# A reordered first step and first pair in a two-stage LoRA block: T2 third, N4 fourth, and the second tile's transposes later

### What does this kernel compute?

```python
def lora_linear(x, W, A, B, idx):                  # per sequence: its adapter idx[b] of 8, rank 16
    return x @ W + (x @ A[idx]) @ B[idx]

gate = lora_linear(x, Wg, Ag, Bg, idx)             # x: 64 sequences x 64 tokens x 512
up   = lora_linear(x, Wu, Au, Bu, idx)             # 512 -> 2048
h    = silu(gate) * up
x    = x + lora_linear(h, Wd, Ad, Bd, idx)         # 2048 -> 512
out  = x + einsum('bct,bcd->bdt', x, weights[idx]) # a 64x64 matrix for each sequence
```

### Which lines change?

- First step: all four x blocks of group 0 are loaded through SyncE's queue, in a row, where two went through ScalarE's; the fourth quad's A rows are gathered by GpSimd instead of SyncE. The quads get banks of their own (the third shares none with the first any more; the fourth shares with the first), a second mask tile `t_f_odd` for odd quads, and masks 1 and 3 come ahead of splits. ScalarE's `copy_p1(1)` waits for three masks instead of four and stands ahead of the fourth split. `NT4` is made earlier. One of seven warm-up matmuls goes.
- Stage two: the third product is HS2 (with T2) and the fourth H22 (with N4), where it was the other way round.
- First pair: h of the second product is loaded ahead of N4, h of the fifth ahead of T3; h of the second product is split ahead of N4; T3 is split two products earlier.
- Pairs after the first: `turn` of the second tile moves from the fifth product to the sixth, its `lora_down` from the sixth to the seventh, with `add_p4` behind it; the mixing inside the second pair moves with H22. The second pair takes the next pair's A rows one product later for its first two parts.

```diff
@@ -50,14 +50,14 @@
 PRODUCTS = 7
-H11, HS1, H22, HS2, H12, HS3, HS4 = range(PRODUCTS)
-WD11, WDT1, WDN4, WDT2, WD21, WDT3, WD22 = range(PRODUCTS)
+H11, HS1, HS2, H22, H12, HS3, HS4 = range(PRODUCTS)
+WD11, WDT1, WDT2, WDN4, WD21, WDT3, WD22 = range(PRODUCTS)
 WD_ORDER = (WDT1, WD11, WDT2, WDN4, WD21, WDT3, WD22)
 AD_SLOTS = (WD11, WDT1, WDN4, WD21)
-AD_SLOT_AFTER = ((4, 5, 6, 6), (1, 2, 4, 5))
+AD_SLOT_AFTER = ((4, 5, 6, 6), (2, 3, 4, 5), (1, 2, 4, 5))
 KIB4 = 4096
-SPINS = 7
+SPINS = 6
@@ -95,6 +95,7 @@
         t_f = at("t_f", 202752, [QR, 2, QT])
+        t_f_odd = at("t_f_odd", 207360, [QR, 2, QT])
         hs1, hs2, hs3 = [at(f"hs{i + 1}", 205312 + i * 2048, [P, HALF]) for i in range(3)]
@@ -143,7 +144,7 @@
         RT = ps[1][:, D:2 * D]
-        T_BANKS = [RT, RA[1], RT, RB[1]]
+        T_BANKS = [RT, RA[1], RB[1], RT]
@@ -238,6 +239,10 @@
+
+        def t_tile(i):
+            return t_f_odd if i < QUADS and i % 2 else t_f
+
         def fresh(s):
@@ -369,12 +374,12 @@
             sp.dma_start(xst[B11][:, :], xg[0, :, B11]).then_inc(x_in[B11], 16)
-            sp.dma_start(xst[B12][:, :], xg[0, :, B12]).then_inc(x_in[B12], 16)
+            for k in (B21, B12, B22):
+                sp.dma_start(xst[k][:, :], xg[0, :, k]).then_inc(x_in[k], 16)
             sp.wait_ge(idx_in, 16)
...
             gather_a_first(2)
-            gather_a_first(3)
             sp.dma_start(tmask[:, :], tok_mask).then_inc(const_in, 16)
@@ -406,13 +411,13 @@
                     load_h(0)
+            load_h(1)
             load_n4()
-            load_h(1)
             load_wd21()
...
             load_h(3)
+            load_h(4)
             load_wdt3()
-            load_h(4)
             load_h(5)
@@ -561,6 +566,7 @@
             gather_a(0, 1)
+            gather_a(0, 3)
             pool.wait_ge(rows_in, 32)
@@ -605,8 +611,6 @@
             act.dma_start(idx_i[0:1, :], idx).then_inc(idx_in, 16)
-            act.dma_start(xst[B21][:, :], xg[0, :, B21]).then_inc(x_in[B21], 16)
-            act.dma_start(xst[B22][:, :], xg[0, :, B22]).then_inc(x_in[B22], 16)
@@ -664,16 +668,16 @@
                 t, c, side = t_st[g % 2], slice((1 - h) * P, (2 - h) * P), slice(h * P, (h + 1) * P)
-                hi(t[0:64, pair, 2 * h, :, :], t_f[:, :, :]).then_inc(t_hi_done, 1)
-                hi(t[64:96, pair, 2 * h, :, :], t_f[32:64, :, :])
-                hi(t[64 * h:64 * h + 32, pair, 1, :, side], t_f[0:32, :, c]).then_inc(t_rest_done, 1)
+                hi(t[0:64, pair, 2 * h, :, :], t_tile(i)[:, :, :]).then_inc(t_hi_done, 1)
+                hi(t[64:96, pair, 2 * h, :, :], t_tile(i)[32:64, :, :])
+                hi(t[64 * h:64 * h + 32, pair, 1, :, side], t_tile(i)[0:32, :, c]).then_inc(t_rest_done, 1)
...
                 if s == 1:
-                    act.wait_ge(t_masked, QUADS)
+                    act.wait_ge(t_masked, 3)
                 if s >= 2:
@@ -825,16 +829,16 @@
             t_hi(0, 2)
+            copy_p1(1)
+            t_hi(0, 3)
             bq_rest(0, 1)
             w_hi_sum(1, 1)
-            t_hi(0, 3)
-            copy_p1(1)
             keep_p5_first()
...
             keep_u2(1)
+            x_first(NT4)
             silu_2(0)
             copy_u3(1)
-            x_first(NT4)
             act.wait_ge(const_in, 32)
@@ -893,38 +897,39 @@
             silu_1(s)
+            h_hi(1)
+            silu_2(s)
             wd_hi(WDN4)
             ad_hi(0, 2)
-            silu_2(s)
             for n in range(PAIRS * PRODUCTS):
...
                     x1_split_hi(p - 1, 0)
-                if n == 0:
-                    h_hi(1)
                 if n + 2 < PAIRS * PRODUCTS:
                     h_hi(n + 2)
+                if n == 2:
+                    wd_hi(WDT3)
                 if i == 6:
                     td_turn(p, 0)
-                if i == 3:
+                if i == 4:
                     td_hi(p, 1)
                 if i == 5:
+                    if p:
+                        td_turn(p, 1)
                     td_hi(p, 0)
...
                     ad_hi(0, 3)
-                if n == 3:
-                    wd_hi(WDT3)
                 if n == 4:
...
                     x1_split_hi(p - 1, 1)
-                if i == (4 if p else 5):
+                if n == 5:
                     td_turn(p, 1)
...
                     for part in range(4):
-                        if i == AD_SLOT_AFTER[p > 0][part]:
+                        if i == AD_SLOT_AFTER[min(p, 2)][part]:
                             ad_hi(p + 1, part)
@@ -1003,13 +1008,14 @@
                 dve.wait_ge(t_done, i + 1)
-                if i:
-                    dve.wait_ge(t_lo_done, 2 * i)
-                    dve.wait_ge(t_rest_done, i)
+                before = i - 1 if i < QUADS else i
+                if before > 0:
+                    dve.wait_ge(t_lo_done, 2 * before)
+                    dve.wait_ge(t_rest_done, before)
                 bank = T_BANKS[q] if g == 0 else RT
...
                     rows = slice(u * QR, (u + 1) * QR)
-                    m = dve.tensor_tensor(t_f[:, u, :].rearrange("p (b t) -> p b t", t=SEQ),
+                    m = dve.tensor_tensor(t_tile(i)[:, u, :].rearrange("p (b t) -> p b t", t=SEQ),
                                           bank[rows, 0:QT].rearrange("p (b t) -> p b t", t=SEQ),
@@ -1019,8 +1025,8 @@
                 dve.wait_ge(t_hi_done, i + 1)
-                lo(t[96:P, pair, 2 * h, :, :], t_f[32:64, :, :], t[32:64, pair, 2 * h, :, :]).then_inc(t_lo_done, 1)
-                lo(t[64 * h + 32:64 * h + 64, pair, 1, :, side], t_f[0:32, :, c], t[0:32, pair, 2 * h, :, c])\
+                lo(t[96:P, pair, 2 * h, :, :], t_tile(i)[32:64, :, :], t[32:64, pair, 2 * h, :, :]).then_inc(t_lo_done, 1)
+                lo(t[64 * h + 32:64 * h + 64, pair, 1, :, side], t_tile(i)[0:32, :, c], t[0:32, pair, 2 * h, :, c])\
                     .then_inc(t_lo_done, 1)
@@ -1268,29 +1274,29 @@
             t_mask(0, 0)
+            t_mask(0, 1)
             x_add(0, 0, None)
             t_lo(0, 0)
-            t_mask(0, 1)
             for k in range(4):
...
             bq_lo(0, 0)
+            t_mask(0, 2)
             x_first(T1)
-            t_mask(0, 2)
+            t_mask(0, 3)
             w_lo_sum(1, 0)
+            t_lo(0, 2)
             x_first(T2)
-            t_lo(0, 2)
-            t_mask(0, 3)
+            t_lo(0, 3)
             bq_lo(0, 1)
             x_first(T3)
-            t_lo(0, 3)
             w_lo_sum(1, 1)
+            x_add(0, 3, None)
             keep_c22_first()
+            x_first(NT4)
             make_h1(0)
-            x_add(0, 3, None)
             make_h2(0)
-            x_first(NT4)
             for s in range(1, STEPS - 1):
@@ -1365,6 +1371,9 @@
             make_c12(s)
+            h_lo(1)
+            make_h2(s)
+            make_h1(s)
             wd_lo(WDN4)
@@ -1383,30 +1392,27 @@
                 if i == 6:
-                    if p == 0:
-                        add_p4(p)
+                    add_p4(p)
                     add_u3(p)
-                if n == 0:
-                    h_lo(1)
-                    make_h2(STEPS - 1)
-                    make_h1(STEPS - 1)
+                if n == 5:
+                    td_add(0, 0)
+                    td_mask(0, 0)
                 if n + 2 < PAIRS * PRODUCTS:
                     h_lo(n + 2)
-                if i == 3:
+                if n == 2:
+                    wd_lo(WDT3)
+                if i == 4:
                     td_add(p, 1)
...
                 if i == 5:
-                    td_add(p, 0)
-                    td_mask(p, 0)
+                    if p:
+                        td_add(p, 0)
+                        td_mask(p, 0)
                     td_lo(p, 0)
-                    if p:
-                        add_p4(p)
                 if n == 1:
...
                     ad_lo(0, 3)
-                if n == 3:
-                    wd_lo(WDT3)
                 if n == 4:
@@ -1420,11 +1426,11 @@
                     make_y(p - 1, 1)
-                if i == AD_SLOT_AFTER[p > 0][1] and more:
+                if i == AD_SLOT_AFTER[min(p, 2)][1] and more:
                     make_ad_diff(p + 1)
...
                     for part in range(4):
-                        if i == AD_SLOT_AFTER[p > 0][part]:
+                        if i == AD_SLOT_AFTER[min(p, 2)][part]:
                             ad_lo(p + 1, part)
@@ -1466,15 +1472,15 @@
                 bank = T_BANKS[q] if g == 0 else RT
-                if g or q == 2:
-                    pe.wait_ge(t_masked, i - 1 if g == 0 else i)
+                if g or q == 3:
+                    pe.wait_ge(t_masked, i if g else 1)
                 a = a_tile(g, q)
...
                                   src[:, n], start=k == 0, stop=k == KT - 1)
-                if i == 3:
+                if i == 2:
@@ -1696,13 +1702,13 @@
                     at = i, k
-                    if p and at == ((HS2, 5) if p == 1 else (HS1, 1)):
```

(7 more changed lines are left out.)

### What does the profiler show before the change?

One profiled execution on the slowest core, in us unless ns is written; L12 is line 12 of the kernel. 1 busy time (PEld: TensorE's weight loads), 2 busy tenths in 40 slices (PEclk: granted clock), 3 DMA queues, 4 the chain that ended last, 5 costly groups with the idle time before them and its releaser, 6 DMA issues.

```text
span 1150.3 us, 19648 instructions
## 1 busy us (share of the span) xinstructions
PE 1128.6 (98%) x6491; PEld 1004.9 (87%) x6491; DVE 898.8 (78%) x1535; ACT 731.1 (64%) x1159; POOL 468.7 (41%) x542
## 2 busy tenths in 40 slices
PE   8799999999999999999999999988999999999998
PEld 7688888888888888888888888888999999999998
DVE  7878878878888888788788888877777677777775
ACT  6766867866777776777687677755444444444443
POOL 7344234235322345324224323326545544555450
PEclk9999999999999999999999999999999999999999
DMA  8396566587665489656569767697787778777772
GB/s 272 111 305 186 165 195 200 181 274 213 193 202 183 119 275 320 191 171 208 177 188 342 231 217 225 192 321 271 279 255 241 246 236 268 245 240 248 256 245 74
DMA packets 190630, 257.72 MB, mean 224 GB/s; under 512 B 18914, under 2 KB 145554, under 8 KB 190402
## 3 DMA queue, kind: packets, MB, share of 16 engines
q1 hardware_dynamic: 158448, 167.10, 45.9%
q0 software_dynamic: 31792, 88.33, 24.3%
q10 hardware_dynamic: 290, 1.05, 0.2%
HBM read 186.15 MB, written 70.25 MB: 223 GB/s over the span
## 4 chain that ended last, share of the span: by engine, by line
PE 93%; DVE 2%; DMA 2%; issue 1%; ACT 1%; SPq 0%; POOL 0%; POOLq 0%; DVEq 0%; ACTq 0%
PE ps L1448 18%; PE ps L1449 17%; PE ps L1450 17%; PE ps L1626 9%; PE ps L1628 9%; PE ps L1627 9%; PE ps L1457 8%; PE ps L1475 3%; DMA h_raw<-h_dram 1%; PE ps L1639 1%; PE ps L1647 1%; PE ps L1648 1%; PE ps L1649 1%; DMA xst<-xg 1%; DVE hl L937 0%
## 5 line engine op out<-in xcount | busy, mean ns | idle before, releaser
L553 POOL DMA_INDIRECT bq_raw<-b,b_rows x192 | 223.9, 1166 | 423.7 <-PE ps L1457 374.4
L1448 PE MATMUL ps<-xo_hi,w_hi 128*128 128x512 f32 x882 | 350.3, 397 | 6.1 <-ACT ps L679 3.0
L1449 PE MATMUL ps<-xo_lo,w_hi 128*128 128x512 f32 x882 | 346.4, 393 | 0.0
L1450 PE MATMUL ps<-xo_hi,w_lo 128*128 128x512 f32 x882 | 344.6, 391 | 0.0
L1448 PEld LDWEIGHTS ps<-xo_hi,w_hi 128*128 128x128 f32 x882 | 166.9, 189 | 41.5 <-ACT ps L679 5.0
L1450 PEld LDWEIGHTS ps<-xo_hi,w_lo 128*128 128x128 f32 x882 | 166.0, 188 | 36.8
L1449 PEld LDWEIGHTS ps<-xo_lo,w_hi 128*128 128x128 f32 x882 | 166.8, 189 | 26.4
L612 ACT ACTIVATE hh<-h_raw 128x1024 fp32r<-128x1024 f32 x112 | 118.0, 1053 | 101.4 <-PE ps L1628 68.8
L937 DVE TENSOR_TENSOR hl<-h_raw,hh 128x1024 fp32r<-128x1024 f32 x112 | 137.1, 1224 | 54.9 <-ACT hh L612 50.4
L1457 PEld LDWEIGHTS ps<-t_st,bq 128*128 128x128 f32 x768 | 117.1, 189 | 15.5
L1457 PE MATMUL ps<-t_st,bq 128*128 128x256 f32 x768 | 121.9, 281 | 0.0
(11 more groups left out here) (190 smaller groups left out, 2491.6 us busy)
## 6 DMA issues: line engine op xcount, KB each, us to landing
h_raw<-h_dram SPq DMA_DIRECT2D x112, 512.0 KB
h_dram<-hs SPq DMA_DIRECT2D x128, 256.0 KB
raw<-packed SPq DMA_DIRECT2D x58, 512.0 KB
h_dram<-h_f SPq DMA_DIRECT2D x96, 256.0 KB
xs<-x POOLq DMA_DIRECT2D x16, 512.0 KB, 5.9
y_out_dram<-xs POOLq DMA_DIRECT2D x30, 256.0 KB, 3.9
xst<-xg SPq DMA_DIRECT2D x14, 512.0 KB, 8.5
bq_raw<-b,b_rows POOLq DMA_INDIRECT x192
```

The costliest lines, as they stand in the source:

```text
L553: pool.indirect_dma_start(bq_raw[n % 2][:, pair, part, :, :].rearrange("r k c -> r (k c)"), None, b_table[piece_of(g, k)], bass.IndirectOf ...
L1448: pe.matmul(bank, st[0], mv[0], start=start and kk == 0, stop=False, skip_group_check=True)
L1449: pe.matmul(bank, st[0], mv[1], start=False, stop=False, skip_group_check=True)
L1450: m = pe.matmul(bank, st[1], mv[0], start=False, stop=kk == 1, skip_group_check=True)
```

### How long did it take before?

| | before |
|---|---|
| median of 3 runs | 1152.94 us (1149.47 to 1153.05) |
| the profiled execution | 1152.06 us, span 1150.3 us |
| mean granted TensorE clock | 0.995 |
| TensorE matmul busy | 1128.6 us (98%) |
| VectorE / ScalarE / GpSimd busy | 898.8 (78%) / 731.1 (64%) / 468.7 us (41%) |
| chain that ended last | PE 93%, DVE 2%, DMA 2%, issue 1%, ACT 1% |

### Faster or slower?

The edit hardly moved the run time (-0.29%).

| | before | after |
|---|---|---|
| median (6 runs each) | 1150.77 us | 1148.01 us (1146.85 to 1149.89) |
| ratio after / before, 95% interval | | 0.9971 [0.9958, 0.9985] |
| span of the profiled execution | 1150.3 us | 1147.9 us |
| TensorE matmul busy | 1128.6 us | 1127.4 us |

The three runs that the forecast starts from had a median of 1152.94 us, all six of the kernel before 1150.77, so the difference is what is compared, not the time forecast. Executions of one kernel differ by a few microseconds here (35 runs of the kernel before lay between 1147.3 and 1154.3 us), so ratios decide, and a trace, which is one execution, shows where.

A forecast was written before the change was run, and what follows sets the result against it. The prediction took TensorE to bound the kernel, with only idle time and the slow clock behind it to be won. It summed 4.0 + 5.5 = 9.5 us to 1143.5 us, between 1138.5 and 1149.5 us.

The forecast's parts named there:

- the pairs behind the second stay as they are: Stage two, pairs after the second: they have no gaps, so no change in their time was forecast.
- The strongest rival: Every pair: later transposition and LoRA delay the last LoRA product's sum, about 1 us in 15 pairs, some 1158 us; slower 0.05.
- The start, 4.0 us forecast: First step: 3.5 us from the copy's wait and the slow clock after it, plus 0.5 us from the earlier first load.
- ScalarE's copy of the first product: Start: needing three masks and coming first, it wins 3.5 of 4.7 us (3.0 us wait, about 1.7 us slow clock).
- the earlier load: Start: the first load comes earlier, counted as 0.5 us won.
- Stage two, 5.5 us forecast: First and second pairs: waits removed or cut, less a charge for the residual sum, about 5.5 us won.
- the sixth product's for T3's split: First pair: TensorE's 3.1 us wait for T3's split and the sum queued behind it; only half taken as won.
- the second product's for its h tile: First pair: wait for the split h tile, 2.9 us together with the fifth product's; h now split first.
- the transposition's 2.0 us in the second pair: Second pair: the transposition's 2.0 us wait goes, as it moves into the sixth product.
- The fifth product's wait for its h tile: First pair: wait for the split h tile, 2.9 us together with the second product's; h now loaded ahead of T3.
- the slow clock only as something to be won: Start: clock 0.52 costs about 1.7 us; first pair: 0.50 from 784 to 787 costs 1.5 us, won at most in part.
- The charge of 1.5 us for the residual sum in the second pair: Second pair: the product with T2 needs the residual sum one product earlier, charged as 1.5 us lost.

### Why was the prediction wrong?

The measured gain is 2.8 us (ratio 0.9971 [0.9958, 0.9985]), and its main cause is the loading of the first four x blocks through one queue: this edit alone, in the kernel before, gave 0.9976 [0.9963, 0.9989]. The rest of the first step alone gave 0.9992 [0.9979, 1.0005], and stage two's edits alone 1.0013 [0.9999, 1.0027]. The forecast was 9.5 us, 4.0 at the start and 5.5 in stage two.

- **That the pairs behind the second stay as they are: right.** From the third pair to the end both kernels took 333.5 to 333.6 us. The strongest rival, that the later transposition and LoRA cost about 1 us in each of 15 pairs, did not come: TensorE is busy for all 325 us between 815 and 1140 us.
- **The start, 4.0 us forecast: the size came near, but by chance, since both of its terms failed.** All edits of the first step together gave 0.9974 [0.9963, 0.9985], some 3.0 us. Of the 4.0, 3.5 were to come from ScalarE's copy of the first product, which no longer waits for a fourth mask, and 0.5 from the earlier load. The load gave about 2.8 us (0.24% of 1151), and the order some 0.9 or nothing.
- **What the load gave.** The first x block was there at 5.9 instead of 7.25 us, so TensorE began 1.3 us earlier. The old loads also left it idle for 2.0 to 2.5 us between the warm-up and the first product, and in two of three traced executions with them the clock was then 0.57 to 0.61 from 8 to 12 us, half speed for most of it, which costs about 1.6 us (4 us times 0.39). In the five traces with the new loads the idle time was 0.2 to 1.4 us, and the clock 1.00. The recorded clocks of all executions point the same way: their mean was 0.9971 over the 12 runs with the loads alone and 0.9963 over the 23 of the kernel before beside them. Span times the missing part of the clock makes that, by estimate, 3.3 us against 4.3: of the 2.4 us by which the mean span fell some 1.0 would be the clock's (give or take as much) and 1.5 that of shorter waits.
- **Why the order of masks gave so little.** VectorE and ScalarE were full there, busy for 3.7 and 3.9 of the 4 us from 30 to 34 us in the changed kernel. The copy's wait of 2.95 us became one of 1.83 us for the low part of T2, which stood behind the third quad's split on VectorE, and that behind B rows that ScalarE waited 2.2 us for. The clock fell to 0.57 behind this wait, as it had fallen to 0.52 behind the old one. With the fourth quad's rows gathered on the old queue ScalarE's wait for B rows went, but in its place ScalarE waited 2.6 us for VectorE's third mask, and the kernel was no faster than the changed one (0.9989 [0.9976, 1.0003]).
- **Stage two, 5.5 us forecast: this step failed.** Its edits alone made the kernel 1.5 us slower by the ratio, or changed nothing; the interval just takes in no change. Some waits did go: the sixth product's for T3's split went from 3.1 to 0.3 us, the second product's for its h tile (1.4 us) went, and so did the transposition's 2.0 us in the second pair. The fifth product's wait for its h tile, which was to go too, was still 1.3 us of 1.55 in the trace of the changed kernel, though three other traces with the new order of stage two show none. But in the first pair TensorE now waited 2.5 us before the third product (the residual sum, queued on VectorE behind N4's split and an h tile that had landed late), 3.05 us before the seventh, for the split of its weight W22, and 1.5 us for the copy of a transposition. Together its idle time there rose from 6.3 to 8.7 us, and the slow clock behind it (0.50) from 3 to 6 us, which is 1.5 us more. That explains the 3.7 us by which the first pair grew from 30.85 to 34.54 us.
- **More time went by at the slow clock.** Over the 12 runs with stage two's edits alone the mean granted clock was 0.9946, over the 35 of the kernel before 0.9962: by estimate 6.2 us of the span lost to the clock against 4.4, 1.8 us more (give or take 0.9). Without this part the spans were 0.8 us shorter, give or take as much, so the waits as a whole hardly changed. The forecast had counted the slow clock only as something to be won.
- **Where that step went wrong in the sum.** It priced each wait by itself and took it out. The first pair needs four loaded weights split by the same two engines, with masks and h tiles between them; once T3 is split earlier, W22 is the late one, behind the second tile's masks, as T3 had been. With W22's split and the second pair's A rows moved out of that place the pair took 31.4 us in a trace, but the transposition then waited 2.3 us and the kernel was no faster (0.9984 [0.9971, 0.9997]). That the two items held these two waits is shown; what sets a lower end for the pair is not.
- **The charge of 1.5 us for the residual sum in the second pair was too high, and left out where it fell due.** There it cost 0.4 us; in the first pair, for which nothing was charged, it ended the 2.5 us wait.

On the loads: in the kernel before, weights and one half of x went through SyncE's queue and the other half through ScalarE's, and the first block came at 7.0 to 7.25 us in three traces; with all in one queue, in the order in which they are needed, it came at 5.5 to 5.9 us in five traces. The DMA engines moved as much in both (346 GB/s from 2 to 7 us before, 348 with the x loads alone). The Trainium skill says in "DMA: Bandwidth & Descriptors", section "Queues, rings and completion order", that each DMA engine takes turns between the queues that have work for it; these times agree with that. That the edit brings the first block earlier is shown; that it does so by this sharing is argued, as no trace shows the blocks' shares one by one.

What stays open: in two traces with the new order of masks (the fourth quad's rows gathered on the old queue, and the order without the x loads) VectorE stood 2.9 and 3.1 us before the third mask although the third quad's matmuls had ended 3.7 and 3.9 us before it began; the profile names `remote` as the releaser in one and TensorE in the other. It delayed a weight's low part and TensorE by 2.5 to 3.4 us, so the order alone might give more without it. In the traces stage two began at 754.1 to 755.4 us with loads and order together (three traces; 757.4 in a fourth, that with the fourth quad's rows gathered on the old queue) and at 756.5 us with the loads alone, so the order may give something on top of the loads; the ratios, 0.9974 for the whole first step and 0.9976 for the loads alone, do not show it. And the ratio 0.9971 of the whole change comes from another set of runs than those of its parts.

### What carries over to other kernels?

When a path is full, a reorder moves its wait to the next late item: before it is counted as a gain, follow the list of each engine past the item, to what will then be last. At a start, put the loads that the first product needs ahead in one queue: here the first block came 1.3 us earlier once half of the blocks no longer came through a second queue beside it, at the same GB/s. An earlier first block is worth its time and, at times, that of a clock that had fallen while TensorE was idle. Where executions of one kernel spread by a few microseconds, test each part of a change alone with many runs, use the trace only for where, and look at the granted clock of all runs, which tells time won from time at the slow clock.

### What did the runs show of the hardware that was not expected?

The clock at the start differed between executions of the same first step: 0.61 from 8 to 12 us in the trace of the kernel before and 1.00 in that with stage two's edits alone, with 2.0 and 2.4 us of idle time ahead of the first product. With the new order of the first step and one warm-up matmul less, but the old loads, it was 0.57 behind 2.5 us.

The slow stretch after a wait in stage two likewise came at different places under the same order of stage two: behind the sixth product's wait of 3.1 and 3.2 us in the kernel before and with the x loads alone (0.50 from 784 to 787 and from 779 to 784 us), and behind the fifth product's wait of 1.7 us with the first step's edits alone (0.50 from 772 to 774 us), while the clock stayed at 0.99 to 1.00 behind a wait of 2.1 us before the fifth product with the x loads alone. Two traces with the same code in a stage can therefore differ there by such a stretch; the one from 784 to 787 us cost 1.5 us (3 us times 0.50).
